# Attention on eight cores: values products of two key tiles in a row, row scores in uneven halves

**Profiler page.** One profiled execution on the slowest core, in us unless ns is written; L12 is line 12 of the kernel. 1 busy time (PEld: TensorE's weight loads), 2 busy tenths in 40 slices (PEclk: granted clock), 3 DMA queues, 4 the chain that ended last, 5 costly groups with the idle time before them and its releaser, 6 DMA issues.

```text
span 437.5 us, 12863 instructions; the slowest of 8 cores (432.4 to 437.5 us)
## 1 busy us (share of the span) xinstructions
PE 402.2 (92%) x5406; PEld 305.8 (70%) x5406; DVE 309.2 (71%) x841; ACT 141.6 (32%) x288; POOL 213.5 (49%) x190
## 2 busy tenths in 40 slices
PE   7865849999999999999999996899899989999997
PEld 3653725676676666666666553678799989999996
DVE  3965642777987877787898645787866666767765
ACT  1850332655655666656545572000000000000000
POOL 8300062587687988958958431654711111113442
PEclk9985785999999999999999997999999999999999
DMA  7898893513423512321300001300000000000112
GB/s 194 197 233 187 186 237 95 121 48 78 121 56 70 121 46 53 98 63 38 96 2 2 2 3 34 129 3 4 1 3 4 3 1 4 3 3 4 42 42 80
DMA packets 16122, 29.64 MB, mean 68 GB/s; under 512 B 2064, under 2 KB 11488, under 8 KB 15936
## 3 DMA queue, kind: packets, MB, share of 16 engines
q1 hardware_dynamic: 15648, 28.71, 26.5%
q10 hardware_dynamic: 416, 0.11, 0.1%
HBM read 18.35 MB, written 10.35 MB: 66 GB/s over the span
## 4 chain that ended last, share of the span: by engine, by line
PE 78%; DVE 9%; DMA 6%; issue 3%; ACT 1%; ACTq 1%; SPq 1%; DVEq 0%
PE ps_m L850 15%; PE ps_o L941 12%; PE ps_m L1016 11%; PE ps_t L1016 11%; PE ps_t L923 10%; PE ps_o L1016 7%; PE ps_o L875 3%; DMA parts_of_k_and_q<-parts 3%; DVE state L823 2%; DMA kstack<-parts_of_k_and_q 2%; PE ps_o L955 1%; DVE before L814 1%; DMA cst<-small_dram 1%; PE ps_k L985 1%; DVE even_sum L809 1%
## 5 line engine op out<-in xcount | busy, mean ns | idle before, releaser
L696 DVE TENSOR_REDUCE row_max<-ps_m 128x1 f32<-128x512 f32 x208 | 125.6, 639 | 56.9 <-PE ps_m L850 56.4
L596 ACT ACTIVATE probs<-ps_t 128x512 f32<-128x512 f32 x177 | 96.2, 594 | 61.4 <-PE ps_t L923 57.5
L446 POOL TENSOR_TENSOR sums<-probs 128x1024 f32<-128x1024 f32 x26 | 61.7, 2373 | 87.8 <-ACT probs L596 87.8
L850 PE MATMUL ps_m<-kstack,qstack 96*128 96x256 f32 x384 | 87.4, 339 | 15.7 <-DMA kstack<-parts_of_k_and_q 9.0
L850 PEld LDWEIGHTS ps_m<-kstack,qstack 96*128 96x128 f32 x384 | 59.6, 201 | 58.3 <-issue 29.4
L446 POOL TENSOR_TENSOR sums<-sums,probs 128x1024 f32<-128x1024 f32 x36 | 85.6, 2377 | 13.6 <-ACT probs L596 9.5
L941 PE MATMUL ps_o<-probs,v 128*32 128x256 f32 x768 | 62.6, 398 | 0.1
L923 PE MATMUL ps_t<-qstack,kstack 98*128 98x256 f32 x354 | 58.6, 286 | 0.0
L555 POOL COPY state<-before 128x104 f32<-128x104 f32 x44 | 12.1, 274 | 82.6 <-DVE before L814 82.6
L923 PEld LDWEIGHTS ps_t<-qstack,kstack 98*128 98x128 f32 x354 | 49.5, 192 | 2.1 <-ACT probs L596 1.7
L1016 PE MATMUL ps_o<-before,w_pairs 128*64 128x91 f32 x960 | 47.7, 241 | 0.0
(11 more groups left out here) (119 smaller groups left out, 447.3 us busy)
## 6 DMA issues: line engine op xcount, KB each, us to landing
parts_of_k_and_q<-parts SPq DMA_DIRECT2D x33, 256.0 KB, 5.0
kstack<-parts_of_k_and_q SPq DMA_DIRECT2D x20, 256.0 KB, 4.5
qstack<-parts_of_k_and_q SPq DMA_DIRECT2D x13, 256.0 KB, 5.1
kstack<-parts_of_k_and_q SPq DMA_DIRECT2D x20, 128.0 KB, 5.1
x_all<-x_dram SPq DMA_DIRECT2D x4, 512.0 KB, 8.7
w_later<-sweep_dram SPq DMA_DIRECT2D x1, 1728.0 KB, 8.7
qstack<-parts_of_k_and_q SPq DMA_DIRECT2D x13, 128.0 KB, 4.1
out_dram<-out_cols SPq DMA_DIRECT2D x3, 416.0 KB, 2.4
```

The costliest lines, as they stand in the source:

```text
L446: engine.tensor_tensor(sums[:, place, :], first, probs[:, tile % P_RING, :], ALU.add).then_inc(s_add[adder], 1)
L596: nc.scalar.activation(probs[:, n % P_RING, 512 * half:512 * half + 512], score_bank(2 * n + half)[0][:, :], ACT.Exp, scale=SCALE).then_in ...
L696: vec.tensor_reduce(row_max[:, p % 2, w, half:half + 1], ps_m[m % M_RING][:, 0:n * L], AX.X, ALU.max).then_inc(s_mr, 1)
L850: last = mm(ps_m[m % M_RING][:, L * k:L * k + L], qstack[0:PARTS, p % Q_RING, h, 128 * qt:128 * qt + 128], kstack[0:PARTS, PLACE[j], h, :] ...
```

**Starting point.**

| what | before |
|---|---|
| median time of three runs | 437.72 us (436.43 to 473.8) |
| the profiled execution, its own time | 439.31 us |
| its span on the slowest core | 437.5 us |
| TensorE matmul busy | 402.2 us (92%) |
| VectorE busy | 309.2 us (71%) |
| ScalarE busy | 141.6 us (32%) |
| GpSimd busy | 213.5 us (49%) |

**Reference program.**

```python
scores = jnp.einsum('btqhd,btkhd->bthqk', qh, kh) / math.sqrt(dh)   # 4 heads of 32 channels
attn = jax.nn.softmax(scores + key_bias, axis=-1)                   # over the keys of all neighbours
out = jnp.einsum('bthqk,btkhd->btqhd', attn, vh).reshape(B, T, L, c)
out = out @ w_out.T + b_out
...
x = x + attention(_gn(x))
x = x + sweeps(_gn(x))      # down, up, right, left: new = cur + relu(conv1d(prev, w)), 15 steps each
```

**Change tried.** At even slots TensorE makes the values products of the two key tiles before, and none at odd slots. The row scores, before one half ahead of the key scores and one behind the values product, are now made behind the key scores: one half at even slots, three at odd slots. VectorE takes the row maxima in the new order.

```diff
+def values_at(s):
+
+    return [divmod(s - 2, 8), divmod(s - 1, 8)] if s % 2 == 0 else []
+
+
+def scores_at(s):
+
+    halves = [(s, 0)] if s % 2 == 0 else [(s - 1, 1), (s, 0), (s, 1)]
+    return [divmod(slot + AHEAD, 8) + (half,) for slot, half in halves]
...
-                q, w = divmod(s + AHEAD, 8)
-                if live(q):
-                    row_maxima(q, w, 0)
-                if live(q):
-                    row_maxima(q, w, 1)
+                for q, w, half in scores_at(s):
+                    if live(q):
+                        row_maxima(q, w, half)
...
-                if live(q):
-                    if w == 0:
-                        for j in KEYS[q]:
-                            pe.wait_ge(s_ks[j], 32)
-                        pe.wait_ge(s_qs[q % Q_RING], 32 * (q // Q_RING + 1))
-                    row_scores(q, w, 0)
                 if live(i) and r < 2 * len(KEYS[i]):
...
+                for q, w, half in scores_at(s):
+                    if not live(q):
+                        continue
+                    if w == half == 0:
+                        for j in KEYS[q]:
+                            pe.wait_ge(s_ks[j], 32)
+                        pe.wait_ge(s_qs[q % Q_RING], 32 * (q // Q_RING + 1))
+                    row_scores(q, w, half)
                 row_sums([product for product in SUM_PRODUCTS.get(s, ()) if product[2] == NONE])
-                p, u = divmod(s - 1, 8)
-                if live(p) and u < 2 * len(KEYS[p]):
+                for p, u in values_at(s):
+                    if live(p) and u < 2 * len(KEYS[p]):
...
                 row_sums([product for product in SUM_PRODUCTS.get(s, ()) if product[2] != NONE])
-                if live(q):
-                    row_scores(q, w, 1)
```

More of the change, by code:

```diff
@@ L926, in _ @@
                         last.then_inc(s_t, 1)
-                row_sums([product for product in SUM_PRODUCTS.get(s, ()) if product[2] == NONE])
-                p, u = divmod(s - 1, 8)
-                if live(p) and u < 2 * len(KEYS[p]):
[L932 to L945, removed]
+                for q, w, half in scores_at(s):
[6 more added lines that the diff above has]
+                    row_scores(q, w, half)
@@ new lines, in _ @@
+                row_sums([product for product in SUM_PRODUCTS.get(s, ()) if product[2] == NONE])
+                for p, u in values_at(s):
+                    if live(p) and u < 2 * len(KEYS[p]):
+                        n = UNIT0[p] + u
+                        j, kt = KEYS[p][u // 2], u % 2
+                        if n == 0:
+                            pe.wait_ge(s_lo, EARLY)
+                        if u == 0:
+                            at_least(pe, s_y, p - 1)
+                            pe.wait_ge(s_v, max(NEEDS[p] + 1, EARLY))
+                        pe.wait_ge(s_e, 2 * n + 2)
+                        for h in range(HEADS):
+                            last = mm(ps_o[p % 2][DH * h:DH * h + DH, 0:L],
+                                      v[:, PLACE[j], C * kt + DH * h:C * kt + DH * h + DH],
+                                      probs[:, n % P_RING, L * h:L * h + L],
+                                      start=(u == 0), stop=(u == 2 * len(KEYS[p]) - 1), skip_group_check=True)
+                        last.then_inc(s_pv, 1)
```

**Predicted.** The prediction took attention to be bound by TensorE. It summed 16 - 3 - 8 = 5 us saved of 437.7, forecasting 432.5 us, between 424 and 439.

**After the run.** The kernel needs nearly the same time, 0.36% less.

The changed kernel takes 436.19 us (median of 20 runs) against 437.76 us before (20 runs). The ratio is 0.9964, with a 95% interval of 0.9947 to 0.9982: faster by 0.36%, which is 1.6 us.

What follows compares the result with a forecast made beforehand.

Steps and rivals of the forecast that it cites:

- The saving: Attention on TensorE: two values products share one visit to the 32-row strips, 47 x 0.34 = 16 us at most.
- The wait for ScalarE: Key scores' second half behind two exponentials: fits barely, 1.35 against 1.44 us; 0.06 us a pair allowed, 3 us lost.
- The wait for VectorE: Output projection at slot 6 waits for the division: some 0.6 us of each of 13 queries, 8 us lost.
- The prediction's 6.0 us for TensorE: TensorE's own work in slots 3 to 6, between slot 3 and the division: 0.72 + 1.72 + 1.40 + 2.15 us.
- VectorE's 6.6 us: From slot 3 to the division: seven row maxima and two reciprocals, 7 x 0.68 + 2 x 0.95 us.
- the ring of three banks: Three row-score halves fill it; if each burst waits for one whole maximum of 0.68 us, 16 us lost, 454 us.

**Why the prediction was wrong: the gain was right, the waits were larger and fed each other.**

The main cause of the small outcome: putting two values products in a row does save 16 us of TensorE's time, and waits of TensorE for VectorE and ScalarE inside the attention take 14 us of it back. With each row maximum and each exponential working on half of its columns, the changed kernel ran 15.6 us under the kernel before (ratio 0.9642); as it is it runs 1.6 us under (0.9964). The 14.0 us between them came back when nothing but the work of these two engines was shortened.

**The saving.** The prediction said that a visit to the 32-row strips costs 0.14 us going in and 0.20 us coming out, that two values products share one, and that 47 shared visits are 16 us. This held. In the trace after, sixteen matmuls of a pair take 1.00 us = 0.57 + 0.43, and 15.6 us were measured once the waits were gone. The Trainium skill says in TensorEngine Tiling (Array Packing), Key Properties, that a change of the tiling mode drains TensorE; the trace agrees, as the weight load behind each visit sits idle for 0.41 us, and the way in and out costs 0.34 us.

**The wait for ScalarE, mis-sized.** The prediction allowed 0.06 us a pair, 3 us in all, because the exponentials end 1.35 us after their key scores began and the bank is wanted again after 1.44. This is the term that was most too small. With the maxima halved a query took 16.30 us, with the exponentials halved too 15.76, so the wait costs 0.54 us a query, against 4 x 0.06 = 0.24; it falls on two of the four pairs, with 0.25 and 0.29 us. For the whole kernel the same two runs differ by 8.0 us (0.9825 and 0.9642), against 3 allowed. Two things were overlooked. What waits for the bank is the weight load, which runs ahead of its matmul: the first one of slot 4 starts at 131.65 us, while the row scores in front of it run until 131.92. And the 0.20 us of coming out of the strips now fall on the key scores themselves (0.67 us instead of 0.48), so that their exponentials begin later: 0.48 us after the key scores' start in the trace after (130.53 to 131.01), 0.27 us in the trace before (132.61 to 132.88). So two exponentials end about 1.61 us after the key scores began, while the weight load for their bank was ready to go after 1.42 (131.95 us) and went at 132.14.

**The wait for VectorE, in another place.** The prediction said 0.6 us a query, 8 us in all, as the output projection at slot 6 would wait for the division behind seven maxima and two reciprocals. The size for a query was close: half maxima took 0.74 us off a query of the changed kernel (17.04 to 16.30). The step itself was wrong, and that its size came near is luck. The division ends at 137.98 us, and the projection begins at 138.49 right behind the row sums, without a wait; from 84 to 230 us none of its weight loads idled longer than the 0.41 us that every load behind the strips does. The prediction's 6.0 us for TensorE left out the product of the maxima (0.32 + 0.22 us) and the 0.19 us that the matmuls behind that product take longer (0.67 instead of 0.48 us; in the trace before 0.43 instead of 0.24). With these 0.73 us its own comparison with VectorE's 6.6 us leaves no wait. TensorE waits earlier, at the third of three row-score halves in a row. Its bank comes free only with the maximum of the even slot, which stands behind a reciprocal in slot 4 (0.26 us lost in slot 5), and behind `y_all` and the low parts in slot 0 (about 0.4 us of the 0.66 us lost in slots 0 and 1), a place that the prediction did not look at. It had named the ring of three banks only as the strongest way to the slow side.

**The sum.** 3 + 8 = 11 us of waits were forecast and 14 us found, so 1.6 us were saved instead of 5. The time of 436.2 us lies inside the range of 424 to 439 us, but the saving is a third of the forecast, and of the two waits one was sized too small and the other put in the wrong place.

**Why neither wait alone explains it.** Half maxima alone bring 6.1 us of the 14.0, half exponentials alone 1.2 us, together 14.0. So what one wait is worth depends on whether the other is still there: ScalarE's 1.2 or 8.0 us, VectorE's 6.1 or 12.8. With the exponentials alone relieved, a query still took 17.04 us: TensorE merely arrived earlier at the wait for VectorE. So in such a query VectorE's wait ends last, and ScalarE's hides behind it. The split of row scores into one half and three does not decide either. With the values products in pairs but two row-score halves in every slot, the kernel ran at 0.9963, the same: the wait of the row scores for VectorE nearly vanished (1.9 us against 6.3 from 84 to 230 us), and the key scores lost 0.49 us to ScalarE where they had lost 0.24. The uneven split with one values product in every slot, as before, saved nothing and cost 2.8 us (1.0063). The three halves are there to keep two key-score products apart, and they pay for that at VectorE.

How much of the 0.66 us in slots 0 and 1 belongs to each wait is read from one trace only, the kernel before was run with half maxima (0.9995) but not with half exponentials, and the gain of 15.6 us was seen with shortened work on two engines, not with a kernel that does all of it.

**What to carry to other kernels.**

When the full engine is made faster by grouping its work, compare the busy time of the others with the shortened period and with the spacing inside it: the engines that fed on an even rhythm now get bursts, and a ring of three banks that covered one slot does not cover a burst of three. Size a wait from the instruction that holds it, here the weight load ahead of the matmul, and lay every long instruction of the other engine (here a reciprocal of 0.95 us) beside the burst. Do not look for such waits in the busy share: over 160 us it fell by 2.4 us only. To see what a change is worth and where it went, shorten the suspected engines one at a time and then together, with a control on the kernel before: single reliefs understate waits that hide each other.

**What the runs showed of the hardware that was not expected.**

A weight load that waits only 0.19 to 0.23 us makes the matmuls behind it 0.24 to 0.26 us longer: 0.72 instead of 0.48 us for four key scores, 0.50 instead of 0.24 us for two row scores. Nothing of such a short wait is hidden in these places. The Trainium skill says in TensorE: Matmul & The Clock Gate, Step-by-step: what each phase is for, that the next weights load while the current matmul runs; in the changed kernel with maxima and exponentials both halved the trace agrees, as the weight loads of the key scores start at 125.53 us, while the row scores' matmuls run until 125.81.

The price of coming out of the strips, 0.20 us, is the same for three kinds of matmuls behind them: row scores (0.67 against 0.47 us, in the kernel before), key scores (0.67 against 0.48 us) and the output projection (0.63 against 0.43 us). The product of the maxima, whose weights have 16 columns, behaves like a strip product itself. It takes 0.32 us behind row scores but 0.20 us right behind a values product, as the kernel with the uneven split alone shows (134.26 us), and the key scores behind it pay 0.19 us.
